# Graph layers with transposes through DRAM: the sums of a half Gram matrix and its transpose move from GpSimd to VectorE, and ScalarE, GpSimd and SyncE work in another order

**Trace summary.** One profiled execution on the slowest core, in us unless ns is written; L12 is line 12 of the kernel. 1 busy time (PEld: TensorE's weight loads), 2 busy tenths in 40 slices (PEclk: granted clock), 3 DMA queues, 4 the chain that ended last, 5 costly groups with the idle time before them and its releaser, 6 DMA issues.

```text
span 2152.1 us, 32085 instructions
## 1 busy us (share of the span) xinstructions
PE 1891.8 (88%) x9048; PEld 1545.5 (72%) x9048; DVE 1545.1 (72%) x4440; ACT 903.2 (42%) x1914; POOL 861.5 (40%) x749
## 2 busy tenths in 40 slices
PE   6999999999888888888988887988888888888885
PEld 6999999977676666677776764767766777666664
DVE  6888888865676776677776663667766767777775
ACT  4777777753333333333333331333333333333332
POOL 5888888842232223233233320233332333322232
PEclk9999999999999999999999998999999999999997
DMA  2233333353555555454554543454454555455534
GB/s 90 98 108 116 117 117 117 123 165 91 120 138 133 141 135 132 127 122 125 130 142 125 151 123 98 111 133 122 122 131 124 143 122 153 128 142 136 134 110 122
DMA packets 440763, 270.00 MB, mean 125 GB/s; under 512 B 288363, under 2 KB 362859, under 8 KB 440716
## 3 DMA queue, kind: packets, MB, share of 16 engines
q1 hardware_dynamic: 440716, 269.43, 46.9%
HBM read 168.63 MB, written 100.73 MB: 125 GB/s over the span
## 4 chain that ended last, share of the span: by engine, by line
issue 22%; DMA 17%; SPq 15%; POOL 10%; PE 6%; ACT 5%; DVE 3%; POOLq 0%; ACTq 0%; DVEq 0%
SPq L93 10%; DMA out_x<-l_s 6%; POOL l_xT L1061 5%; DMA l_kT<-kernel_blocks 4%; SPq L985 3%; DMA half_blocks<-l_turned 3%; DMA kernel_blocks<-l_turned 3%; PE wide L1557 2%; ACT l_s L1135 2%; POOL l_kT L1056 2%; PE l_ring L1520 1%; PE l_ring L1503 1%; DMA norm_rows<-l_rn 1%; DMA l_halfT<-half_blocks 1%; PE l_ring L1524 1%
## 5 line engine op out<-in xcount | busy, mean ns | idle before, releaser
L1056 POOL TENSOR_TENSOR l_kT<-l_kT 128x512 fp32r<-128x512 f32 x64 | 81.8, 1279 | 708.5 <-ACT l_kT L1129 708.5
L1478 PE MATMUL l_ring<-l_wvo,l_xT 128*128 128x512 f32 x1536 | 353.4, 389 | 0.0
L1478 PEld LDWEIGHTS l_ring<-l_wvo,l_xT 128*128 128x128 f32 x1536 | 288.3, 188 | 59.9
L1520 PE MATMUL l_ring<-l_xT,l_wg 128*128 128x512 f32 x640 | 198.7, 445 | 134.8 <-DVE l_uT L1209 133.8
L1050 POOL TENSOR_TENSOR l_half<-l_half,l_halfT 128x1024 f32<-128x1024 f32 x64 | 156.3, 2443 | 393.1 <-DMA l_halfT<-half_blocks 393.1
L1209 DVE TENSOR_TENSOR l_uT<-l_ring,l_uT 128x512 fp32r<-128x512 f32 x256 | 167.2, 682 | 179.9 <-ACT l_uT L1093 176.5
L1520 PEld LDWEIGHTS l_ring<-l_xT,l_wg 128*128 128x128 f32 x640 | 125.4, 207 | 192.2 <-DVE l_uT L1209 168.7
L1557 PE MATMUL wide<-l_uT,l_xT 128*128 128x512 f32 x1024 | 252.5, 406 | 0.0
L1135 ACT ACTIVATE l_s<-l_s,l_nmr,l_rstd 128x512 f32<-128x512 f32 x128 | 97.0, 806 | 350.2 <-POOL l_nmr L1045 350.2
L1557 PEld LDWEIGHTS wide<-l_uT,l_xT 128*128 128x128 f32 x1024 | 205.9, 201 | 47.0
L1209 DVE TENSOR_TENSOR l_v<-l_ring,l_v 128x512 fp32r<-128x512 f32 x128 | 88.2, 689 | 191.8 <-ACT l_v L1093 188.4
(11 more groups left out here) (146 smaller groups left out, 3475.2 us busy)
## 6 DMA issues: line engine op xcount, KB each, us to landing
l_x_tr<-out_x SPq DMA_DIRECT2D x128, 256.0 KB, 5.0
half_blocks<-l_turned SPq DMA_DIRECT2D x256, 128.0 KB, 2.9
l_halfT<-half_blocks SPq DMA_DIRECT2D x64, 512.0 KB, 4.3
l_s<-out_x SPq DMA_DIRECT2D x32, 1024.0 KB, 5.3
out_x<-l_s SPq DMA_DIRECT2D x64, 512.0 KB, 4.3
a_x_in<-in_x SPq DMA_DIRECT2D x32, 512.0 KB, 3.2
a_x_res<-in_x SPq DMA_DIRECT2D x32, 512.0 KB, 4.1
out_x<-a_yout SPq DMA_DIRECT2D x32, 512.0 KB, 2.8
```

The costliest lines, as they stand in the source:

```text
L1478: ins = nc.tensor.matmul(ring[:, bank], lhs(l, k), rhs(r, k), start=(n == 0), stop=(n == 3 * len(ks) - 1))
L1520: nc.tensor.matmul(ring[:, bank], w[:, h, k, of], xT[:, HI, k], start=(k == COLUMNS[j][0] and h == HI), stop=False)
```

**Timings so far.**

| what | before |
|---|---|
| median of 3 runs | 2150.54 us |
| profiled execution, its own time | 2153.91 us |
| its span | 2152.1 us |
| PE busy | 1891.8 us (88%) |
| PEld busy | 1545.5 us (72%) |
| DVE busy | 1545.1 us (72%) |
| ACT busy | 903.2 us (42%) |
| POOL busy | 861.5 us (40%) |
| granted TensorE clock, mean | 0.952 |
| PE busy in 1560 to 1660 us | 85.00 us of 100 |

**Computes.**

```python
def _L2_gnn_ref(h, causal_mask, W_lang, W_grav, W_V, W_O, gate_logit, log_sigma):   # causal_mask = adj
    z_l = jnp.einsum('bnd,ed->bne', h, W_lang)
    z_g = jnp.einsum('bnd,ed->bne', h, W_grav)
    v = jnp.einsum('bnd,ed->bne', h, W_V)
    not_eye = 1.0 - jnp.eye(N, dtype=h.dtype)
    zn = z_l / jnp.maximum(jnp.linalg.norm(z_l, axis=-1, keepdims=True), EPS)
    A_l = jnp.maximum(jnp.einsum('bnd,bmd->bnm', zn, zn), 0.0) * not_eye
    sq = jnp.sum(z_g * z_g, axis=-1, keepdims=True)
    d2 = jnp.maximum(sq + jnp.swapaxes(sq, -1, -2) - 2.0 * jnp.einsum('bnd,bmd->bnm', z_g, z_g), 0.0)
    sigma = jnp.exp(log_sigma)
    A_g = jnp.exp(-d2 / (2.0 * sigma * sigma)) * not_eye
    K_l = _row_stochastic_causal(A_l, causal_mask)
    K_g = _row_stochastic_causal(A_g, causal_mask)
    w_l = jax.nn.sigmoid(gate_logit)
    K = w_l * K_l + (1.0 - w_l) * K_g
    out = jnp.einsum('bnm,bmd->bnd', K, v)
    return jnp.einsum('bnd,ed->bne', out, W_O)
x = _layernorm(x + _L2_gnn_ref(x, adj, ...), axis=-1)
x = _layernorm(x + _L3_gnn_ref(x, adj, ...), axis=-1)
```

**Modification.** The sum of each Gram half and its transpose is made by VectorE in two parts and no longer by GpSimd. GpSimd makes the row scales right after the norms, and the low part of the kernel of b = 1 in the next turn. ScalarE splits the kernel of b = 0 after the last projection and that of b = 1 in the next turn. SyncE issues its transfers in another order, with a semaphore per batch for each reload; VectorE turns the second half between two residuals.

```diff
             def step(u, previous, pair, following, names, layer):
                 order = order_of(u, names, layer)
-                for b in range(B):
-                    swap_half(u, b)
+                half_blocks_out(u, 0)
+                norms_out(u, 0)
+                half_back(u, 0)
+                half_blocks_out(u, 1)
+                norms_back(u, 0)
+                half_back(u, 1)
+                norms_out(u, 1)
+                if following is not None:
+                    sp.wait_ge(xT_ready, ND * u + 2 * ND)
+                    operands.load_blocks(sp, following)
+                norms_back(u, 1)
                 if previous is not None:
                     for b in range(B):
                         store(u - 1, previous, b)
                     sp.wait_ge(y_stored, START + 16 * B * u)
                 sp.dma_start(s[:], pair_rows(pair)).then_inc(xres_loaded, 16)
-                if following is not None:
-                    sp.wait_ge(xT_ready, ND * u + 2 * ND)
-                    operands.load_blocks(sp, following)
-                for b in range(B):
-                    swap_kernel(u, b)
+                swap_kernel(u, 0)
                 if "b3" in names:
                     sp.wait_ge(ring_free, order.filled("b3"))
                     operands.load_vo(sp, layer + 1)
+                swap_kernel(u, 1)
...
             # GpSimd, turn
                 norms(u, 0)
+                if before:
+                    kernel_low(u - 1, 1)
                 if ahead:
                     x_low(u + 1, 1 - par, 2)
                     x_low(u + 1, 1 - par, 3)
                 norms(u, 1)
-                whole_gram(u, 0)
                 if before:
                     row_scales(u - 1, 0)
                     row_scales(u - 1, 1)
-                whole_gram(u, 1)
                 kernel_low(u, 0)
-                kernel_low(u, 1)
...
             # ScalarE, turn
                 halves_out(1, 0)
+                if before:
+                    kernel_high(u - 1, 1)
                 halves_out(1, 1)
...
-                highs("v1", "v2")
-                exps(1)
-                highs("v3")
+                highs("v1", "v2", "v3")
...
-                highs("l0", "l2", "l1")
+                highs("l0")
+                exps(1)
+                highs("l2", "l1", "l3", "o0", "o1", "o2", "o3", "g0", "g2", "g1", "g3")
                 kernel_high(u, 0)
-                highs("l3", "o0", "o1", "o2", "o3", "g0", "g2", "g1", "g3")
-                kernel_high(u, 1)
...
             # VectorE
+                def whole_gram(b):
+                    dve.wait_ge(halfT_loaded[b], 16 * (u + 1))
+                    whole = half[:, NC * b:NC * (b + 1)].rearrange("p c g (m q t) -> p (c g m) q t", q=P // BLOCK, t=BLOCK)
+                    other, each = halfT[:, b].rearrange("p q x t -> p x q t"), NC * 2 * NC // 2
+                    for part in range(2):
+                        of = slice(each * part, each * (part + 1))
+                        nc.vector.tensor_tensor(whole[:, of], whole[:, of], other[:, of],
+                                                ALU.add).then_inc(gram_whole, 1)
...
                     residual(u - 1, 0, order)
+                half_transposed(1)
+                if before:
                     residual(u - 1, 1, order)
-                half_transposed(1)
-                if before:
                     row_moments(u - 1, 0)
                     attended(u - 1, 1, order)
-                lows("v0", "v1")
+                lows("v0")
+                whole_gram(0)
+                lows("v1")
                 scaled_adjacency(0)
...
                 lows("l0")
+                whole_gram(1)
                 scaled_adjacency(1)
                 cosines(1)
```

More of the change, by code:

```diff
@@ L891, in kernel_similarity_layers @@
         half_out = sem("half_out")
-        halfT_loaded = sem("halfT_loaded")
+        halfT_loaded = [sem(f"halfT_loaded{b}") for b in range(B)]
         half_turned = sem("half_turned")
@@ L895, in kernel_similarity_layers @@
         rn_out = sem("rn_out")
-        rows_loaded = sem("rows_loaded")
+        rows_loaded = [sem(f"rows_loaded{b}") for b in range(B)]
         k_out = sem("k_out")
-        kT_loaded = sem("kT_loaded")
+        kT_loaded = [sem(f"kT_loaded{b}") for b in range(B)]
         k_turned = sem("k_turned")
@@ L965, in _, with half_blocks_out @@
             operands.load_z(sp, 1)
-            def swap_half(u, b):
+            def half_blocks_out(u, b):
                 sp.wait_ge(half_turned, BC * (B * u + b + 1))
@@ L972, in swap_half, with norms_out @@
                                  turned[of].rearrange("s (r x) -> s r x", r=P // BLOCK)).then_inc(half_out, 16)
+            def norms_out(u, b):
                 sp.wait_ge(rn_ready, B * u + b + 1)
@@ L975, in swap_half, with half_back, norms_back @@
                              rn[:, NC * b:NC * (b + 1)]).then_inc(rn_out, 16)
+            def half_back(u, b):
                 sp.wait_ge(half_out, BLOCK_LOADS * (B * u + b + 1))
-                sp.dma_start(halfT[:, b].rearrange("p q x t -> p (q x t)"), half_dram[b]).then_inc(halfT_loaded, 16)
+                sp.dma_start(halfT[:, b].rearrange("p q x t -> p (q x t)"), half_dram[b]).then_inc(halfT_loaded[b], 16)
+            def norms_back(u, b):
                 sp.wait_ge(rn_out, 16 * (B * u + b + 1))
-                sp.dma_start(rows[:, b], rn_dram[b].partition_broadcast(P)).then_inc(rows_loaded, 16)
+                sp.dma_start(rows[:, b], rn_dram[b].partition_broadcast(P)).then_inc(rows_loaded[b], 16)
             def swap_kernel(u, b):
@@ L987, in swap_kernel @@
                 sp.wait_ge(k_out, BLOCK_LOADS * (B * u + b + 1))
-                sp.dma_start(kT[:, b].rearrange("p q x t -> p (q x t)"), k_dram[b]).then_inc(kT_loaded, 16)
+                sp.dma_start(kT[:, b].rearrange("p q x t -> p (q x t)"), k_dram[b]).then_inc(kT_loaded[b], 16)
             def store(before, pair, b):
@@ L1045, in row_scales @@
                 nc.gpsimd.tensor_tensor(nmr[:, of], nmean[:, of], rstd[:, of], ALU.mult).then_inc(ln_step, 1)
[L1047 to L1051, removed]
             def kernel_low(u, b):
@@ L1084, in _ @@
             pairs(pool, turn)
+            kernel_low(LAYERS * PAIRS - 1, 1)
             for b in range(B):
@@ L1127, in kernel_high @@
             def kernel_high(u, b):
-                act.wait_ge(kT_loaded, 16 * (B * u + b + 1))
+                act.wait_ge(kT_loaded[b], 16 * (u + 1))
                 nc.scalar.activation(kT2[:, HI, b].rearrange("p m (c q t) -> p (m c) q t", q=P // BLOCK, t=BLOCK),
@@ L1157, in exps @@
                 def exps(b):
-                    act.wait_ge(gram_whole, B * u + b + 1)
+                    act.wait_ge(gram_whole, 2 * (B * u + b + 1))
                     for i in range(NC * b, NC * (b + 1)):
@@ L1192, in _ @@
             pairs(act, turn)
+            kernel_high(LAYERS * PAIRS - 1, 1)
             for b in range(B):
@@ L1356, in kernel_transposed @@
                             "p (m r t) -> p m r t", m=NC, t=BLOCK)).then_inc(k_turned, 1)
+                def whole_gram(b):
[6 more added lines that the diff above has]
+                                                ALU.add).then_inc(gram_whole, 1)
                 def scaled_adjacency(b):
-                    dve.wait_ge(rows_loaded, 16 * (B * u + b + 1))
+                    dve.wait_ge(rows_loaded[b], 16 * (u + 1))
                     for c in range(NC):
@@ L1367, in cosines @@
                 def cosines(b):
-                    dve.wait_ge(gram_whole, B * u + b + 1)
+                    dve.wait_ge(gram_whole, 2 * (B * u + b + 1))
                     for i in range(NC * b, NC * (b + 1)):
@@ L1426, in turn @@
                     residual(u - 1, 0, order)
-                    residual(u - 1, 1, order)
                 half_transposed(1)
                 if before:
+                    residual(u - 1, 1, order)
                     row_moments(u - 1, 0)
                     attended(u - 1, 1, order)
-                lows("v0", "v1")
+                lows("v0")
+                whole_gram(0)
+                lows("v1")
                 scaled_adjacency(0)
```

**After the run.** New time over old: 0.9458, so faster.

The kernel after takes 2029.59 us, median of 4 runs (2026.57 to 2037.76), against 2150.3 us before beside it. The ratio is 0.9458, 95% interval 0.9404 to 0.9512: faster by 5.4%.

The account below looks back on a forecast made before the run. TensorE sets the pace in the layers, stalled by ScalarE once per turn of about 50 us. Some 30 turns at 4.5 us give 135 us: 2150.5 - 135 = 2015 us, 8 in 10 between 1965 and 2080 us.

Parts of the forecast that it names:

- the place of the kernel copies in ScalarE's order: In the layers' turns, ScalarE's kernel copy waits 12.42 us ahead of l3 and g copies, stalling TensorE 4.87 us.
- The wait before the last projection, g3, ends with VectorE's transposes of the second kernel, 3.0 us sooner: At a turn's end, VectorE's transposes and low part free the bank at about 1647.1, not 1650.10: 3.0 us.
- the first kernel's blocks were gone no earlier: In SyncE's queue, block loads still stand ahead of the kernel blocks, so those hardly leave earlier.
- About 2 us of wait is left, and most of the slow clock goes, 1.7 us per turn: On TensorE behind the remaining wait of about 2 us, most slow clock goes: twice 0.86, about 1.7 us.
- The sums cost VectorE 2.7 us per turn and fit: On VectorE, two halves cost 1.4 us, 2.7 us per turn, fitting in its idle time of over a quarter.
- The second sum's operand lands 6 us late and holds every bank behind it: Operand shares DMA engines with block loads; VectorE holds banks, turns lose some 1 us net: 2180 us; slower 0.07.
- Freeing the value banks earlier helps a little: In each turn, freeing value banks earlier and turning the first half before the row scales helps a little; no size given.

**Why the prediction was right, and which terms were off.**

The main cause of the result is the place of the kernel copies in ScalarE's order, as forecast: before the change ScalarE waited for the reloaded transpose of the kernel matrix (12.42 us in one turn) in front of the copies that free the banks of the last projections. Moved alone, on the kernel before, the kernel copies, with GpSimd's low parts that follow them, give a ratio of 0.9325 [0.929, 0.9361], 2001.59 us; put back alone in the kernel after, they take the whole gain away, 0.9996 [0.9979, 1.0014]. The sums moved to VectorE alone give 0.9975, and SyncE's order put back in the kernel after leaves 0.9534. The forecast of 2015 us (1965 to 2080) stands beside 2029.59 us measured; that it came so near is in part luck, as two misses of opposite sign stand below. Point by point:

- **The wait before the last projection, g3, ends with VectorE's transposes of the second kernel, 3.0 us sooner: right.** Counted from the first matmul of the turn's Gram halves, g3 started 1650.10 - 1603.39 = 46.71 us later before the change and 1507.88 - 1463.98 = 43.90 us after: 2.8 us in these turns, and 2.7 us in the mean of the regular turns (46.00 and 43.31 us). The transposes of the second kernel started after 42.28 us and 42.50 us: the first kernel's blocks were gone no earlier, as forecast.
- **About 2 us of wait is left, and most of the slow clock goes, 1.7 us per turn: this step failed.** The forecast kept TensorE's arrival fixed. But the value banks' waits (51.2 us over the span, 1.8 after) went too, so TensorE came earlier and stood 3.15 us. Behind that wait the granted clock was still slow in most turns: g3 took 3.57 us before (1653.67 - 1650.10), 3.05 us after (1510.93 - 1507.88), where the kernel with the copies alone moved needs 1.95 us. So the term gave 0.5 us in this turn and 0.65 us in the mean (3.32 and 2.67 us); with the copies alone moved it would have been nearly right, 1.36 us (3.32 and 1.96 us). With 2.8 us that is 3.3 us per turn against 3.37 measured and 4.5 forecast (the forecast's own terms, 3.0 and 1.7, make 4.7), 101 us in 30 turns and not 135.
- **The turn between the layers was not counted.** In SyncE's new order the loads of the next layer's weights stand ahead of the second kernel's blocks; that turn went from 94.84 to 74.38 us. These 20.5 us were not forecast and by luck made up for more than half of the 34 us that the term above fell short. With the old order of SyncE put back in the kernel after, it takes 92.89 us.
- **The sums cost VectorE 2.7 us per turn and fit: right in price, 81.8 us / 32 = 2.6 us.** Not foreseen was that VectorE's busy time would fall, from 1545.1 to 1529.5 us. Three of its groups that take no part in the sums fell by 89.6 us together: the products of the Gram halves from 77.2 to 48.9 us, those of the row norms with the adjacency from 75.0 to 48.4 us, and an instruction of 128x2 elements in the layer norm from 45.6 to 10.9 us (712 ns each before, 170 ns after). In the kernel with the copies alone moved, a two-input VectorE instruction beside GpSimd's sum took 2.61 us, and its twin right behind it 0.41 us; the mean of that group is 589 ns there and 420 ns in the kernel after. The Trainium skill, "SBUF — State Buffer", section "SBUF: two separate sides", says that a GpSimd instruction that reads SBUF and a VectorE instruction with two SBUF inputs lock a shared port pair for the whole instruction, so that the later one blocks; this trace agrees, the 2.61 us instruction starting 0.07 us behind the sum and ending 0.28 us behind it. That the sums' place explains all of the fall is not shown.
- **The second sum's operand lands 6 us late and holds every bank behind it: this rival did not come.** VectorE waited 2.9 us in the whole run for the reloaded halves.
- **"Freeing the value banks earlier helps a little": hardly, and not here.** On the kernel before, the sums' move that frees them gave 0.25%. With the copies moved, the kernel with the sums on VectorE and the old order of SyncE is at 0.9534, the one without them at 0.9325. What TensorE wins at the value banks it waits off before g3, because the next limit stands still: SyncE's queue. With the first kernel's blocks put ahead of the wait for the stores and the residual's load in the kernel after, the ratio is 0.8916 [0.8883, 0.8949], with VectorE's sums in place. Filling the wait with matmuls that nothing reads brought the full clock back for g3 and gave little, 0.938 [0.9348, 0.9413] against 0.9458 [0.9404, 0.9512] for the change: VectorE waited 3.10 us for the kernel blocks as before. Both kernels ran on another chip, each beside the kernel before.

What stays open: these two kernels, with the blocks sent earlier and with the wait filled, are built on the kernel after, not on the one with the old order of SyncE. There the sums cost 2%: a regular turn takes 46.30 us, against 44.34 us with the copies alone moved. Of these 1.96 us, g3 takes 1.45 us (3.41 against 1.96 us in the mean, at the slow clock behind a wait of 3.81 us and not 0.71 us), and g3 starts 0.5 us later, as do the second kernel's transposes. How much of the 0.5 us is the slow clock on the Gram halves and how much the kernel blocks wasn't separated.

**What to carry to other kernels.**

An engine that works in a fixed order must not wait for a round trip through DRAM in front of the copies that free another engine's buffers: put such a consumer where nothing stands behind it, in the next turn if its reader allows it. Before adding up the waits that a change removes, find what ends the turn next: here the transfer of the kernel blocks in SyncE's queue, so that time won earlier in the turn came back as a longer wait. And give the turns outside the loop a line of their own in the sum; one of them was worth a sixth of the gain.

**What the runs showed of the hardware that was not expected.**

The length of a wait alone does not decide the clock. In the kernel after, two waits of 3.02 us before g3, one turn apart, were followed by four matmuls that took 2.07 us and 1.20 us:

```profile
1023.92 2.07 PE L1540 MATMUL l_ring<-l_xT,l_wg 128*128 128x512 f32 x4 [3.02 <-DVE l_uT L1216]
...
1069.53 1.20 PE L1540 MATMUL l_ring<-l_xT,l_wg 128*128 128x512 f32 x4 [3.02 <-DVE l_uT L1216]
```

In the kernel with the copies alone moved, a wait of 1.94 us that ended at 1527.58 us was followed by slow matmuls; the granted clock in its windows (stretch, length, busy us of PE, PEld, DVE, ACT, POOL, clock, DMA share, GB/s) was

```profile
1521.00:1525.60 4.60, 4.60 (x21) 3.47 (x19) 2.92 (x4) 2.13 (x4) 1.72 (x1) 1.00 0.93 335
...
1529.20:1532.20 3.00, 3.00 (x9) 2.32 (x8) 2.79 (x8) 0.60 (x1) 0.00 (x0) 0.50 1.14 345
1532.40:1539.00 6.60, 6.60 (x30) 5.41 (x30) 5.83 (x22) 1.80 (x3) 0.00 (x0) 1.00 0.93 162
```

that is, at 1529.20, 1.6 us after the wait had ended, it was at 1.2 GHz and no longer at 2.4, and it rose again some 3 us later. Behind a wait of 1.83 us in the kernel with the filled wait, on another chip, it stayed at 2.4 GHz (1.00 in every stretch read from 1513.10 to 1530.00 us).

The four loads of x blocks hold SyncE's queue for 7.21 us in one turn before the change, and for 9.30 us in one after it, where they follow the reload of the second half, with only the store of the norms, 0.42 us, between them:

```profile
1531.33 9.30 SPq L93 DMA_DIRECT2D l_x_tr<-out_x  x4
```

In the 24 turns of each kernel that show the four loads in one row, they take 7.36 us in the mean before and 8.72 us after; with SyncE's old order put back in the kernel after they take 7.56 us. So a transfer's place in the order changes not only when it starts but how long it holds up the queue behind it; why, no run here shows.
